# Out-projections in fp16 halves, scaled by powers of two found on chip

## The chip, the cores and the metric

One core of a Trainium2 chip. The metric is the device time of one launch in microseconds, as a median of runs. The profile is one further execution, recorded by the hardware profiler: TensorE (PE, with its weight loads apart as PEld), VectorE (DVE), ScalarE (ACT), GpSimd (POOL), and SyncE (SP), which issues every DMA here.

## The reference

A perceiver layer on `x` (16 x 64 x 1024, so 1024 tokens of width 1024) and a context of which the first 64 rows of each batch count, all in fp32:

```python
x = x + xattn(layernorm(x), ctx, Wq, Wkv_expand, Wout)          # 16 heads of 64, causal, ... @ Wout.T
x = x + attn(layernorm(x), w_qkv, b_qkv, w_fc, b_fc)            # one k and v head, causal, ... @ w_fc + b_fc
x = x + ffn(layernorm(x), W_fc, W_proj)                         # ternary weights, relu squared, rms norm
```

The two out-projections, `out @ Wout.T` and `out @ w_fc`, are what the change is about. Each multiplies a 1024 x 1024 result of attention with a 1024 x 1024 weight.

## The kernel before, in words

Every engine has its own hand-written, in-order program; they meet at semaphores. SP's program is one queue: a wait in it holds every DMA behind it.

**Precision.** A factor of a product is held as a high and a low part, and a product is three matmuls: high x high, high x low, low x high. Before, both parts of attention's output (`ot`) and of the weights (`wpair`) are fp32r. ACT rounds the high part, DVE or POOL subtracts it for the low part.

**Cross rounds** (`cross_round(t)`, t = 1 to 7, lines 535 to 577 on PE, 1073 to 1085 on ACT). Round t projects the queries of block t with weights `wt[u]` against the resident `xt`: eight steps q(0) to q(7), one for each block k of the contraction. Between them PE places the scores of block t-1 and, from t = 2, the transposed probabilities and the value products of block t-2 (line 498, after q(4)). After q(6) it calls `next_weights(t)`: it waits until `wnat`, the one buffer of natural weights, holds block t+1, and transposes its first half; the second half follows q(7). Then come keys and values of the next block. On ACT a round is: round the kv weights, take probabilities, exponential (line 1037), `out_high` of block t-2 (line 1047, waits for the value products), `weight_high` of block t+1 twice (line 985), then the projections. On DVE the last thing in a round is `scale_probs` (lines 1368 to 1370).

**SP in the cross rounds.** Iteration t of a loop waits until weight block t-1 has been rounded and loads block t of `wq` to `wnat`, waits for the rounded kv weights of the round before and loads the next two to `kvnat`. What PE asks for in `next_weights(t)` is the load of iteration t+1.

**Out-projection** (`output_projection(p)`, p = 0 cross, p = 1 self). Eight steps; a step is half the tokens by a pair of weight blocks: 8 k x 4 token tiles x 3 products = 96 matmuls of 256 columns (line 599). The first two steps are laid among the last attention work (`output_start`). DVE's `add_step` adds the result to the residual (line 1483) and takes statistics; PE may not start step s before the addition of step s-2. For p = 0 the weights are transposed by PE; for p = 1 they are loaded in place (`natural_block` on ACT, `split_out` on POOL) and POOL also adds the bias (line 342). Two weight pairs are resident and are written in turn, so a pair's rounding waits for the step that read it last.

**Self rounds** (`self_round(t)`). As the cross rounds, but DVE also quantises one block of the FFN weights in each (lines 1432 to 1453), and POOL splits a weight block (line 324) and scales a ternary block (line 350).

The FFN behind it (lines 739 and 781) is not touched.

Of the kernel before, what the change touches and what calls it, by code (L numbers as in the profile page):

```python
# [18 lines left out]
ALU = mybir.AluOpType  # L19
# [8 lines left out]
P = 128  # L28
# [67 lines left out]
def perceiver_layer(nc, x, ctx, wq, wkv, wout, wqkv, bqkv, wfc, bfc, w1, w2, out):  # L96
# [17 lines left out]
    with es:  # L114
# [39 lines left out]
        ot = [at("ot_hi", OT, [P, NB, T], F32R), at("ot_lo", OT + 32768, [P, NB, T], F32R)]  # L154
# [8 lines left out]
        ctxnat = at("ctxnat", OT + 16384, [P, BP, C], F32)  # L163

# [15 lines left out]
        wpair = [at("wpair0", WB + 4096, [P, 2, 2, KD, P], F32R), at("wpair1", XT + 32768, [P, 2, 2, KD, P], F32R)]  # L180
        wt = [[wpair[0][:, u, part] for part in range(2)] for u in range(2)]
# [34 lines left out]
        x_spilled = sem("x_spilled")  # L216
        kdup_in, out_done = sem("kdup_in"), sem("out_done")
# [41 lines left out]

        turned_in = {}  # L260
# [20 lines left out]
        def out_weights(b):  # L281

            return [wpair[(b // 2) % 2][:, b % 2, part] for part in range(2)]
# [10 lines left out]
        def _(pool):  # L294
# [59 lines left out]
            def split_out(t):  # L354
                split_low(out_weights(t), wnat, t + 5 * NB + 2)

            for b in range(2, NB + 2):
                split_low(wt[b % 2], wnat, b + (4 * NB + 2))
                if b > 2:
                    scale_ternary(b - 3, (b + 1) % 2)  # L360
# [30 lines left out]
        def _(pe):  # L391
            banks, spare = Banks(), Banks()

            def transpose_group(blocks, ident_of=ident, view=lambda t: t):
# [6 lines left out]
                return b, n  # L401

# [181 lines left out]
            cross_round(1, 1, False)  # L584
            for t in range(2, NB):
                cross_round(t, t % 2, True)

# [4 lines left out]
            def output_step(p, step, *ks):  # L592

                pair, half = step // 2, step % 2
                for k in ks:
                    for i in range(4 * half, 4 * half + 4):
                        part = pj[half][(i % 4) // 2][:, (i % 2) * WIDE:(i % 2 + 1) * WIDE]
                        for op, wp in ((0, 0), (0, 1), (1, 0)):
                            last = nc.tensor.matmul(part, ot[op][:, k, i * P:(i + 1) * P],  # L599
                                                    wpair[pair % 2][:, :, wp, k, :],  # L600
# [126 lines left out]
            self_round(1, 1, False)  # L727
            for t in range(2, NB):
# [76 lines left out]
        def _(sp):  # L805
# [20 lines left out]
            with sp.Fori(1, NB) as t:  # L826
# [4 lines left out]
                load_w(kvnat[:, 1, :], rows_of(wkv, t + NB), kvnat_in)  # L831
            def load_wout(t):
# [144 lines left out]
        def _(act):  # L977
            banks, spare, proj = Banks(), Banks(), Count()

            def round_high(dst, dim, done, in_spare=False):  # L980
# [4 lines left out]
                nc.scalar.activation(dst, src, ACT.Copy).then_inc(done, 1)  # L985
# [58 lines left out]
            def out_high(p, t):  # L1044
                act.wait_ge(pv_done, t + (NB * p + 1))
                for two in range(2):
                    nc.scalar.activation(out_part(0, t, two), sc[two][:, :].rearrange("p (b q) -> p b q", b=BP),
                                         ACT.Copy).then_inc(o_hi, 1)
# [24 lines left out]
            def cross_round(t, u, attend):  # L1073
# [11 lines left out]
                take_projection(u, vT, v_ready)  # L1085

# [533 lines left out]
```

## Time and profile before

| what | us |
|---|---|
| median of 3 runs (1067.58 to 1071.2) | 1069.48 |
| profiled execution, its own time | 1069.13 |
| its span, first to last instruction | 1067.3 |
| PE busy in it | 1028.6 (96%) |
| DVE, ACT, POOL busy | 656.2, 477.1, 298.5 |

A row of the timeline gives start, duration, engine, line, operation, output <- input, shape, count, and in brackets the idle time ahead of it with the one who ended it. Matmuls overlap: one lasts longer than the distance to the next, so their cost is read from start to start.

### The profile page before, as it was taken

How to read it: one execution, taken by the hardware profiler on the slowest of the kernel's cores; microseconds unless marked ns; L12 is line 12 of the kernel's file. 1: busy time of each engine (PE TensorE's matmuls, PEld its weight loads, DVE VectorE, ACT ScalarE, POOL GpSimd, SP SyncE). 2: the span in 40 equal slices, each digit the busy share in tenths (PEclk: the TensorE clock that was granted, in tenths of full speed). 3: DMA queues.
4: the chain of work that ended last, by engine and by line, in shares of the span. 5: the costliest groups of instructions: out<-in, count | busy, mean ns of one | idle time of the engine just before them, and what ended most of it. 6: DMA issues, size and time to landing. Idle time of an engine off the chain costs nothing.

```text
span 1067.3 us, 18833 instructions
## 1 busy us (share of the span) xinstructions
PE 1028.6 (96%) x7836; PEld 717.0 (67%) x7836; DVE 656.2 (61%) x1063; ACT 477.1 (45%) x808; POOL 298.5 (28%) x153
## 2 busy tenths in 40 slices
PE   4799999999999999999998999999999999999998
PEld 4688888799998777789997444444444545454543
DVE  5535444444333699766965979889987675655501
ACT  3333343420114343431314677878789534454420
POOL 2100000000022222346613465565556222222200
PEclk9899999999999999999999999999999999999999
DMA  8010111024206422335315233233334444546441
GB/s 256 6 55 31 31 34 46 27 90 162 60 1 211 134 65 86 99 115 184 101 68 227 103 125 128 100 119 115 106 126 146 132 140 146 195 160 197 145 141 40
DMA packets 78787, 118.91 MB, mean 111 GB/s; under 512 B 5552, under 2 KB 50608, under 8 KB 78448
## 3 DMA queue, kind: packets, MB, share of 16 engines
q1 hardware_dynamic: 78704, 117.72, 33.6%
q8 instruction: 62, 1.02, 0.4%
q14 instruction: 21, 0.17, 0.1%
HBM read 88.08 MB, written 29.36 MB: 110 GB/s over the span
## 4 chain that ended last, share of the span: by engine, by line
PE 85%; DVE 10%; ACT 2%; issue 1%; POOL 1%; DMA 1%; SPq 0%; DVEq 0%; ACTq 0%; POOLq 0%
PE pj L781 21%; PE pj L739 19%; PE pj L421 18%; PE pj L599 16%; PE tr L399 7%; PE sc L498 1%; PE sc L475 1%; PE sc L408 1%; DVE wb L1435 1%; DMA ctxnat<-in_ctx 1%; DVE gsq L1439 1%; DVE gsum L1432 1%; DVE xt_lo L1295 1%; DVE sm L1352 1%; DVE sm L1361 1%
## 5 line engine op out<-in xcount | busy, mean ns | idle before, releaser
L781 PE MATMUL pj<-hsplit,ternT 128*128 128x512 f16 x1024 | 225.9, 379 | 0.0
L350 POOL TENSOR_TENSOR wb<-wb,gscale 128x1024 bf16<-128x1024 bf16 x64 | 122.5, 1914 | 241.7 <-DVE wb L1437 241.7
L599 PE MATMUL pj<-wpair,ot_hi 128*128 128x256 f32 x1024 | 188.2, 285 | 1.6 <-DVE xd L1483 1.5
L781 PEld LDWEIGHTS pj<-hsplit,ternT 128*128 128x128 bf16 x1024 | 99.7, 98 | 114.1
L599 PEld LDWEIGHTS pj<-wpair,ot_hi 128*128 128x128 f32 x1024 | 159.2, 192 | 2.7 <-DVE xd L1483 1.7
L421 PE MATMUL pj<-xt_hi,wpair 128*128 128x512 f32 x512 | 157.2, 408 | 1.9 <-DVE xt_lo L1295 1.9
L739 PE MATMUL pj<-xf_hi,ternT 128*128 128x512 f16 x512 | 154.5, 381 | 0.0
L739 PE MATMUL pj<-xf_lo,ternT 128*128 128x512 f16 x512 | 154.5, 381 | 0.0
L599 PE MATMUL pj<-wpair,ot_lo 128*128 128x256 f32 x512 | 144.8, 283 | 0.0
L1123 ACT ACTIVATE turned<-tr,up 128x128 bf16<-128x128 bf16 x256 | 69.6, 383 | 110.0 <-PE tr L399 110.0
L1432 DVE TENSOR_REDUCE gsum<-wb 128x16 f32<-128x1024 bf16 x64 | 77.7, 1214 | 59.4 <-ACT wb L1108 51.0
L421 PEld LDWEIGHTS pj<-xt_hi,wpair 128*128 128x128 f32 x512 | 92.4, 191 | 20.4 <-issue 2.1
L599 PEld LDWEIGHTS pj<-wpair,ot_lo 128*128 128x128 f32 x512 | 98.0, 191 | 0.0
L336 POOL TENSOR_TENSOR acc<-acc,sq 128x1024 f32<-128x1024 f32 x32 | 85.3, 2666 | 35.4 <-ACT sq L1236 35.3
L739 PEld LDWEIGHTS pj<-xf_lo,ternT 128*128 128x128 bf16 x512 | 50.3, 98 | 60.6 <-issue 1.1
L739 PEld LDWEIGHTS pj<-xf_hi,ternT 128*128 128x128 bf16 x512 | 49.3, 98 | 55.4 <-issue 1.6
L421 PE MATMUL pj<-xt_lo,wpair 128*128 128x512 f32 x256 | 80.6, 397 | 0.0
L1435 DVE TENSOR_TENSOR wb<-wb,ginv 128x1024 bf16<-128x1024 bf16 x64 | 78.4, 1225 | 2.2
L1548 DVE TENSOR_TENSOR hsplit<-hq,hsplit 128x1024 f16<-128x1024 f32 x32 | 63.3, 1979 | 26.6 <-ACT hsplit L1232 26.1
L324 POOL TENSOR_TENSOR swt_lo<-swnat,swt_hi 128x1024 fp32r<-128x1024 f32 x1 | 2.4, 2410 | 256.0 <-ACT swt_hi L1156 256.0
L324 POOL TENSOR_TENSOR wpair<-wnat,wpair 128x1024 fp32r<-128x1024 f32 x16 | 38.9, 2432 | 115.4 <-ACT wpair L1101 115.4
L1108 ACT ACTIVATE wb<-wf 128x1024 bf16<-128x1024 f32 x64 | 68.2, 1065 | 4.1 <-DMA wf<-in_L_ffn_W_proj 3.7
(135 smaller groups left out, 1379.6 us busy)
## 6 DMA issues: line engine op xcount, KB each, us to landing
wf<-in_L_ffn_W_fc SPq DMA_DIRECT2D x32, 512.0 KB, 3.6
ternary_kept<-turned SPq DMA_DIRECT2D x64, 256.0 KB, 2.0
ternT<-ternary_kept SPq DMA_DIRECT2D x64, 256.0 KB, 2.7
wf<-in_L_ffn_W_proj SPq DMA_DIRECT2D x32, 512.0 KB, 4.1
xs<-in_x SPq DMA_DIRECT2D x2, 2048.0 KB, 13.8
wnat<-in_L_xattn_Wq SPq DMA_DIRECT2D x8, 512.0 KB, 3.2
wnat<-in_L_xattn_Wout SPq DMA_DIRECT2D x8, 512.0 KB, 3.3
xs<-in_x SPq DMA_DIRECT2D x4, 1024.0 KB, 10.5
```

The lines of the kernel that those rows point to most:

```text
L336: nc.gpsimd.tensor_tensor(acc[:, :], acc[:, :], sq[:, :], ALU.add).then_inc(acc_done, 1)
L350: nc.gpsimd.tensor_tensor(part, part, gscale[u][:, :].unsqueeze(2).to_broadcast([P, GR, GROUP]), ALU.mult).then_inc(tern_ready, 1)
L399: last = nc.tensor.transpose(view(tr[b])[:, m * P:(m + 1) * P], src, ident_of[:, :])
L421: last = nc.tensor.matmul(pj[s][n][:, :], w[wp][:, k, :], m[mp][:, k, n * BANK:(n + 1) * BANK], start=(k == 0 and wp == mp), stop=(k == kn ...
L599: last = nc.tensor.matmul(part, ot[op][:, k, i * P:(i + 1) * P], wpair[pair % 2][:, :, wp, k, :], start=(k == 0 and op == wp and i % 2 == ...
L739: last = nc.tensor.matmul(pj[u][n][:, :], ternT[c % RING][:, k, :], xf[part][:, k, n * BANK:(n + 1) * BANK], start=(k == 0 and part == 0), ...
L781: last = nc.tensor.matmul(pj[s][n][:, :], ternT[q][:, k, :], hsplit[:, blk, part, n * BANK:(n + 1) * BANK], start=(blk == 0 and part == 0) ...
L1108: nc.scalar.activation(wb[c % 3][:, :], wf[c % 2][:, :], ACT.Copy).then_inc(wb_ready, 1)
L1123: last = nc.scalar.activation(turned[c % 2][:, k, :], src[:, k * P:(k + 1) * P], ACT.Copy, scale=up2[:, blk:blk + 1])
L1432: link(nc.vector.tensor_reduce(gsum[:, :], w, AX_X, ALU.add, apply_absolute_value=True))
L1435: link(nc.vector.tensor_tensor(w, w, ginv[:, :].unsqueeze(2).to_broadcast([P, GR, GROUP]), ALU.mult))
L1548: nc.vector.tensor_tensor(hsplit[:, c, 1, :], hq[u][:, :], hsplit[:, c, 0, :], ALU.subtract).then_inc(h_low, 1)
```

## The change

`ot` and the out-projection weights become fp16 high and low parts. fp16 has a narrow range, so each is multiplied by a power of two before rounding (`o_up` for attention's output, `ow_up` for the weights) and the sum by the inverse (`y_down`) when DVE adds it to the residual. The powers are found on chip: a bound of the values from sums of squares of the context and the value weights (`value_bound`), or from the largest value (`self_bounds`); a bound of the weights from the sum of squares of each row. For the last, SP loads all of `wout` and `w_fc` once more, 16 blocks of 512 KB, through one buffer `scan`, and ACT squares each in the cross rounds (`scan_square`). A sum over partitions is one small matmul (`bound_sums`) with all-ones weights. The halves take less room, so all eight weight blocks have a place (`owt`) and the wait of a pair for its last reader goes.

The core of the diff, with what is new on each queue:

```diff
-        ot = [at("ot_hi", OT, [P, NB, T], F32R), at("ot_lo", OT + 32768, [P, NB, T], F32R)]
+        ot = [at("ot_hi", OT, [P, NB, T], F16), at("ot_lo", OT + 16384, [P, NB, T], F16)]
+        owt = [at(f"owt{pair}", OT + 32768 + 8192 * pair, [P, 2, 2, KD, P], F16) for pair in range(4)]
...
+        def scans_in(t):
+            return 3 if t in (5, 6) else 2
...
             def split_out(t):
-                split_low(out_weights(t), wnat, t + 5 * NB + 2)
+                hi, lo = out_weights(t)
+                pool.wait_ge(scaled, 3)
+                pool.wait_ge(w_hi, t + 5 * NB + 2)
+                nc.gpsimd.tensor_scalar(wnat[:, :, :], wnat[:, :, :], ow_up[:, 1:2], None,
+                                        ALU.mult).then_inc(out_scaled, 1)
+                pool.wait_ge(out_scaled, t + 1)
+                nc.gpsimd.tensor_tensor(lo, wnat[:, :, :], hi, ALU.subtract).then_inc(w_split, 1)
...
             cross_round(1, 1, False)
+            bound_sums(2, 1)
             for t in range(2, NB):
                 cross_round(t, t % 2, True)
+                if t == 5:
+                    bound_sums(1, 2)
...
-            with sp.Fori(1, NB) as t:
+            load_w(wvnat[:, :, :], wkv[NB * P:2 * NB * P, :].rearrange("(t p) c -> p t c", p=P), wv_in)
+
+            def load_scan(i):
+
+                wait_if(sp, scan_done, i)
+                load_w(scan[:, :], rows_of(wout if i < NB else wfc, i % NB), scan_in)
+
+            scans = 0
+            for t in range(1, NB):
                 sp.wait_ge(w_hi, t * 2)
                 load_w(flat, rows_of(wq, t), wnat_in)
                 sp.wait_ge(kv_hi, t * 2)
                 load_w(kvnat[:, 0, :], rows_of(wkv, t), kvnat_in)
                 load_w(kvnat[:, 1, :], rows_of(wkv, t + NB), kvnat_in)
+                if t == 1:
+                    sp.wait_ge(xn_ready, TT)
+                for _ in range(scans_in(t)):
+                    load_scan(scans)
+                    scans += 1
...
+            def scan_square(i):
+                act.wait_ge(scan_in, 16 * (i + 1))
+                nc.scalar.activation(scan[:, :], scan[:, :], ACT.Square,
+                                     accum_out=scanned[:, i:i + 1]).then_inc(scan_done, 1)
...
                 exponentials(0, t - 1)
                 if attend:
+                    if t == 2:
+                        act.wait_ge(scaled, 1)
                     out_high(0, t - 2)
-                weight_high(1 - u, 0)
-                weight_high(1 - u, 1)
+                first = sum(scans_in(r) for r in range(1, t))
+                scan_square(first)
+                scan_square(first + 1)
+                if t < NB - 1:
+                    weight_high(1 - u, 0)
+                    weight_high(1 - u, 1)
+                else:
+                    act.wait_ge(scaled, 2)
+                    out_weight_high(0)
                 take_projection(u, qT, q_ready)
                 take_projection(1 - u, kT, k_ready)
+                if scans_in(t) > 2:
+                    scan_square(first + 2)
...
+            def largest_square(src, arrived, col):
+
+                dve.wait_ge(arrived, 16)
+                link(nc.vector.tensor_tensor(src[:, :, :], src[:, :, :], src[:, :, :], ALU.mult))
+                link(nc.vector.reduce_sum(each[:, :], src[:, :, :], AX_X))
+                link(nc.vector.reduce_max(largest[:, col:col + 1], each[:, :], AX_X))
...
+            def value_bound():
+
+                largest_square(ctxnat, ctx_in, 0)
+                largest_square(wvnat, wv_in, 1)
+                told(bounds_ready, 1)
+                take_sums(2)
...
             cross_round(1, 1, False)
-            with rounds(dve, 1, NB // 2, banks.per(16) + [(step, 6), (wh, 4), (kh, 4), (oh, 4)]) as r:
-                for u in range(2):
-                    cross_round(r * 2 + u, u, True)
+            value_bound()
+            for t in range(2, NB):
+                cross_round(t, t % 2, True)
+                if t == 5:
+                    weight_bound()
...
                     for b in range(4, NB):
-                        if b % 2 == 0:
-                            act.wait_ge(y_full, STEPS + b - 2)
                         natural_block(b)
...
-                        last = nc.vector.tensor_tensor(part, pj[half][n][:, :].rearrange("p (a c) -> p a c", a=2),
-                                                       part, ALU.add)
+                        last = nc.vector.scalar_tensor_tensor(part, pj[half][n][:, :].rearrange("p (a c) -> p a c", a=2),
+                                                              y_down[:, p:p + 1], part, ALU.mult, ALU.add)
...
                 if attend:
-                    out_low(t - 2)
+                    out_low(1, t - 2)
                     banks.skip(1)
+                else:
+                    self_scales()
                 quantise(t - 1, 1 - u, True)
```

## Rows read from the trace of the kernel before

**Rows 1.** Busy time by stretch: cross rounds, first out-projection (columns in the header).

```profile
core 0: us, PE busy (x) PEld busy (x) DVE busy (x) ACT busy (x) POOL busy (x), PEclk, DMA share, GB/s
40.00:213.00 173.00, 171.66 (x1658) 139.91 (x1659) 73.62 (x100) 65.47 (x118) 0.00 (x0) 0.99 0.11 35
213.00:316.00 103.00, 102.98 (x967) 101.97 (x966) 38.66 (x85) 15.98 (x25) 9.53 (x6) 1.00 0.26 82
```

**Rows 2.** Timeline of PE in the first out-projection.

```profile
235.01 0.40 PE L599 MATMUL pj<-wpair,ot_hi 128*128 128x256 f32 x2
...
235.37 0.40 PE L599 MATMUL pj<-wpair,ot_hi 128*128 128x256 f32 x2
```

**Rows 3.** Timeline of PE in the second half of the FFN, 16-bit operands.

```profile
904.25 0.61 PE L399 MATMUL tr<-identb,wb 128*128 128x128 bf16 x8
904.70 7.07 PE L781 MATMUL pj<-hsplit,ternT 128*128 128x512 f16 x32
911.61 0.61 PE L399 MATMUL tr<-identb,wb 128*128 128x128 bf16 x8
```

**Rows 4.** Timeline of PE in cross round 2.

```profile
73.85 0.71 PE L421 MATMUL pj<-xt_hi,wpair 128*128 128x512 f32 x2
...
83.85 1.16 PE L498 MATMUL sc<-pT,vnat 64*64 64x64 f32 x64
...
87.81 0.60 PE L399 MATMUL tr<-ident,wnat 128*128 128x128 f32 x4
```

**Rows 5.** Timeline of ACT, end of round 1 and middle of round 2.

```profile
67.75 0.60 ACT L985 ACTIVATE wpair<-tr 128x512 fp32r<-128x512 f32 x1 [1.23 <-PE tr L399]
...
85.18 1.09 ACT L1047 ACTIVATE ot_hi<-sc 128x512 f32 x2 [0.22 <-PE sc L498]
```

**Rows 6.** Timeline of SP: the weight load for round 2, two loads in succession.

```profile
68.53 0.33 SPq L807 DMA_DIRECT2D wnat<-in_L_xattn_Wq  x1
...
343.13 1.11 SPq L807 DMA_DIRECT2D wf<-in_L_ffn_W_fc  x2
```

**Rows 7.** DMA view: median us to landing; then the two loads from 343.13.

```profile
wnat<-in_L_xattn_Wq SPq DMA_DIRECT2D x8, 512.0 KB, 3.2
...
wf<-in_L_ffn_W_fc SPq DMA_DIRECT2D x1, 512.0 KB, 5.6
...
wf<-in_L_ffn_W_fc SPq DMA_DIRECT2D x1, 512.0 KB, 6.3
```

**Rows 8.** Groups by form: shapes, xcount | busy us, mean ns | idle before.

```profile
L1228 ACT ACTIVATE hq<-hq 128x1024 f32<-128x1024 f32 x32 | 33.8, 1057 | 1.0
...
L1361 DVE TENSOR_TENSOR sm<-sm,rowmax 128x1024 f32<-128x1024 f32 x16 | 20.0, 1249 | 0.6
L1360 DVE TENSOR_REDUCE rowmax<-sm 128x16 f32<-128x1024 f32 x16 | 19.4, 1215 | 0.3
...
L1440 DVE TENSOR_REDUCE bound<-gsq 128x1 f32<-128x16 f32 x32 | 5.4, 170 | 1.1
```

**Rows 9.** Timeline of DVE, its last instruction of cross round 1.

```profile
70.52 1.22 DVE L1370 TENSOR_TENSOR probs<-probs,rinv 128x1024 f32<-128x1024 f32 x1
```

**Rows 10.** Busy time by stretch, two stretches at half clock (columns as in rows 1).

```profile
26.76:33.59 6.83, 3.42 (x16) 3.45 (x17) 5.96 (x19) 1.99 (x4) 3.05 (x3) 0.50 0.00 1
40.41:43.83 3.42, 3.42 (x9) 2.65 (x9) 0.00 (x0) 0.41 (x1) 0.00 (x0) 0.50 0.00 0
```

**Rows 11.** Timeline of PE at two waits, and a value product of the self rounds.

```profile
40.16 0.97 PE L421 MATMUL pj<-xt_hi,wpair 128*128 128x512 f32 x2 [1.93 <-DVE xt_lo L1295]
...
373.82 1.16 PE L498 MATMUL sc<-pT,vself 64*64 64x64 f32 x64 [0.69 <-DVE pT L1378]
...
505.63 0.50 PE L599 MATMUL pj<-wpair,ot_hi 128*128 128x256 f32 x2 [1.45 <-DVE xd L1483]
```

**Rows 12.** Timeline of DVE in self round 2 and self out-projection, with POOL there.

```profile
369.37 1.29 DVE L1352 TENSOR_TENSOR sm<-sc,mask 128x512 f32<-128x512 f32 x2
...
515.54 4.48 DVE L1433 TENSOR_SCALAR gscale<-gsum 128x16 bf16<-128x16 f32 x1
...
515.36 4.62 POOL L342 TENSOR_TENSOR xd<-xd,bias_wide 128x2048 f32<-128x2048 f32 x1
```

More of the change, by code:

```diff
@@ L163, in perceiver_layer @@
         ctxnat = at("ctxnat", OT + 16384, [P, BP, C], F32)
+        wvnat = at("wvnat", OT + 24576, [P, NB, C], F32)
+        scan = at("scan", SCR + 16384, [P, D], F32)
+        scanned = at("scanned", CONST + 3776, [P, 2 * NB], F32)
+        largest = at("largest", CONST + 3840, [P, 2], F32)
+        each = at("each", CONST + 3872, [P, NB], F32)
+        sums = at("sums", CONST + 3904, [P, 2], F32)
+        expo2 = at("expo2", CONST + 3936, [P, 2], I32)
+        field = at("field", CONST + 3968, [P, 2], I32)
+        powers = at("powers", CONST + 4000, [P, 8], F32)
+        o_up, ow_up, y_down, downs = [powers[:, 2 * i:2 * i + 2] for i in range(4)]
         xs = at("xs", SCR, [P, TT, D], F32)
@@ L281, in out_weights @@
         def out_weights(b):
-            return [wpair[(b // 2) % 2][:, b % 2, part] for part in range(2)]
+            return [owt[b // 2][:, b % 2, part] for part in range(2)]
         STEPS = NB
@@ L401, in transpose_group, with bound_sums @@
                 return b, n
+            def bound_sums(width, n):
+                pe.wait_ge(bounds_ready, n)
+                b, k = banks.next()
+                wait_if(pe, tr_free[b], k - 1)
+                nc.tensor.matmul(tr[b][:, 0:width], ones[:, 0:1].to_broadcast([P, P]), largest[:, 0:width],
+                                 start=True, stop=True).then_inc(tr_full[b], 1)
             def spare_group(blocks):
@@ L727, in _ @@
             self_round(1, 1, False)
+            bound_sums(2, 3)
             for t in range(2, NB):
@@ L1206, in self_round @@
                     take_ternary(t - 2)
+                else:
+                    banks.skip(1)
             to_bf16(0)
@@ L1299, in f32, with out_weight_low @@
                 return ap.bitcast(F32)
+            def out_weight_low(b):
+                for g in range(2):
+                    hi, lo = [part[:, 4 * g:4 * g + 4, :] for part in out_weights(b)]
+                    bank_of, _n = banks.next()
+                    wh.add()
+                    dve.wait_ge(w_hi, wh.now())
+                    nc.vector.scalar_tensor_tensor(lo, tr[bank_of][:, :].rearrange("p (a c) -> p a c", a=4), ow_up[:, 0:1],
+                                                   hi, ALU.mult, ALU.subtract).then_inc(tr_free[bank_of], 1)
@@ new lines, in weight_scale, with weight_bound @@
+            def weight_scale(p):
+                link(nc.vector.tensor_scalar(expo2[:, 0:1], sums[:, 0:1].bitcast(I32), 24, None, ALU.logical_shift_right))
+                power(ow_up[:, p:p + 1], expo2[:, 0:1], -1.0, 204.0)
+                power(downs[:, 1:2], expo2[:, 0:1], 1.0, 50.0)
+                link(nc.vector.tensor_tensor(y_down[:, p:p + 1], downs[:, 0:1], downs[:, 1:2], ALU.mult))
+            def weight_bound():
+                dve.wait_ge(scan_done, NB)
+                link(nc.vector.reduce_sum(largest[:, 0:1], scanned[:, 0:NB], AX_X))
+                told(bounds_ready, 2)
+                take_sums(1)
+                weight_scale(0)
+                told(scaled, 2)
```

108 lines of the change are left out of this document (78 added, 30 removed).

## The prediction

> **What bounds the kernel now.** I read the busy times by stretch first. In the cross rounds PE works 171.66 of 173 us and in the first out-projection 102.98 of 103 [rows 1]: nothing else is late there, so a matmul made shorter is time won, and a wait of PE is time lost, one for one. Then PE's timeline, from start to start, for the price of a matmul; then the queues around one cross round (PE, ACT, SP, DVE), because the change puts new work on three of them; last the stretches with a low granted clock.
>
> **The gain: fp16 in the out-projections.** Three matmuls of 256 fp32r columns take 235.37 - 235.01 = 0.36 us, 120 ns each [rows 2]. No 16-bit matmul of 256 columns is in the trace, but two neighbours are: 8 of 128 columns in 904.70 - 904.25 = 0.45 us, 56 ns, and 32 of 512 columns in 911.61 - 904.70 = 6.91 us, 216 ns [rows 3]. Each has a weight load of its own, so the loads don't bound either. Straight between them, 256 columns take 56 + 160 x 128/384 = 109.3 ns. The gain is 10.7 ns x 768 = 8.2 us for each projection, between 0 (it stays at 120) and twice as much.
>
> The Trainium skill, "TensorE: Matmul & The Clock Gate", section "Back-to-back issue gap", has a stream of load and matmul pairs at about 81 ns for 128 columns and 131 ns for 512. By that rule 256 columns would take some 98 ns (an estimate between its two figures), and both projections together would gain 34 us. The rows differ from it, 216 ns for 512 columns, and so does the sum.
>
> In the first projection all 8.2 us are PE's. DVE's scaled low parts and additions have 38.66 of 103 us to themselves [rows 1], and lie beside. In the second PE already waits 1.45 us for DVE's addition before step 3 [rows 11], so what step 2 gains (96 x 10.7 ns = 1.0 us) only lengthens that wait. There POOL gets a second operation per weight block, and DVE's small operations wait for POOL: one on 16 elements lasted 4.48 us, and ended with POOL's addition of the bias, at 520.0 [rows 12]. I take 1.8 us for that (0 to 4) and keep 8.2 - 1.0 - 1.8 = 5.4.
>
> The Trainium skill, "GPSIMD Engine Reference", section "1. Specifications", says that GpSimd's interfaces to SBUF are shared with VectorE, and contend with some of VectorE's modes. By that rule the eight added POOL operations speak against the change; the 4.48 us row agrees.
>
> The wait of a weight pair for its last reader goes, and is worth nothing: PE shows no wait for weights in the first projection [rows 1], and what it waits for in the second is DVE. Gain: 13.6 us.
>
> **The price: what stands ahead of a weight load in SP's queue.** This is the largest term. PE asks in round t, after q(6), for the weights of block t+1. Before, SP issued that load at 68.53 for round 2 [rows 6], right behind ACT's rounding, which ended at 67.75 + 0.60 = 68.35 [rows 5], 0.18 us; PE wanted it at 87.81 [rows 4], 19 us later. Now SP's iteration t ends with two `scan` loads through one buffer, and the load PE wants stands behind the second. The second waits for ACT's square of the first, and in ACT's program that square stands in round t behind `out_high`, which waits for the value products that PE starts at 83.85 [rows 4]. In the times of round 2:
> - ACT ends `out_high` at 85.18 + 1.09 = 86.27 [rows 5]. A Square of 128x1024 takes 1.06 us [rows 8]: 87.33. (That it also sums, and that `out_high` reads a scale, is in no row; up to 0.2 us each, in the range.)
> - SP issues the second scan load at 87.33 + 0.18 = 87.51 and the weight load right behind. A lone load of 512 KB lands in 3.2 us [rows 7]. Of two in succession the second was issued some 0.7 us behind the first (both issues fill 1.11 us [rows 6]) and landed 6.3 us after its issue against 5.6 [rows 7]: 1.4 us later. The weights land at 87.51 + 3.2 + 1.4 = 92.1.
> - PE wanted them at 87.81 and waits 4.3 us. Behind it stand q(7), the second half of the weights and the products of keys and values; all of the round moves.
>
> In rounds 5 and 6 a third scan load stands ahead, which waits for the square of the second: that lands at 90.7, is squared by 91.8, and the third and the weights land by 91.8 + 0.2 + 3.2 + 1.4 = 96.6, a wait of 8.7 us. In round 7 what waits is the first block of `wout`. Round 1 has no value products, but its square stands behind the exponential, at about the same distance; I take it as the others. Sum: 5 x 4.3 + 2 x 8.7 = 38.9 us. The other new loads and waits on SP lie beside: the kv weights behind are wanted a round later.
>
> **`value_bound`, between rounds 1 and 2.** PE's `bound_sums` waits for DVE to square and sum 128x2048 twice. At 1024 elements a tensor-tensor takes 1.25 us and a reduction 1.22, at 16 elements 0.17 [rows 8]; doubled less what is fixed, 2.35 + 2.28, and 0.17 for the maximum: 4.8, twice 9.6 us. DVE begins at the end of its round 1, 70.52 + 1.22 = 71.74 [rows 9]; PE ended that round at 73.85 [rows 4]. PE waits 9.6 - 2.1 = 7.5 us. The nine tiny operations behind (0.2 us each) lie under q(0) and q(1) of round 2. `weight_bound` behind round 5 has no large operation and no wait.
>
> **The clock.** PE was idle 1.93 us ahead of 40.16 [rows 11], and from 40.41 to 43.83 the granted clock was 0.50 (1.2 GHz) with PE busy all the time [rows 10]: 1.7 us lost. In the other stretch, 26.76 to 33.59, it was at 0.50 for 6.83 us, half of that idle [rows 10]: again 1.7 us. The wait of 1.45 us at 505.63 cost nothing more [rows 11]. The seven waits for weights and the one for `value_bound` are all longer than 1.93 us: 8 x 1.7 = 13.6 us, from 0 (no fall) to 27 (twice as long, as the longer stretch, but busy).
>
> **`self_scales`.** In self round 1 DVE takes 13 linked small operations of 0.2 us, one wait for PE's sum (about 1 us), and some waiting for POOL beside it (how long that can get is in [rows 12]), ahead of a quantisation. DVE had no idle time there: its mask of round 2 at 369.37 [rows 12] shows none, and PE already waited 0.69 us for its copy at 373.82 [rows 11]. So what DVE gets, PE loses: 4 us (0 to 6).
>
> **Sum.** 38.9 + 7.5 + 13.6 + 4 - 13.6 = 50.4 us. The profiled execution took 1069.13 us, 0.35 less than the median of 1069.48, which is inside the runs' spread. 1069.1 + 50.4 = 1119.5, rounded to 1120.
>
> **Rivals.**
> - *The weight loads stay covered* (not slower). If ACT's square ran ahead of `out_high`, it would have to end by 87.81 - 4.6 - 0.2 = 83.0 in the times of round 2; from there on PE waits for nothing. What is left is 1069.1 - 13.6 + 7.5 + 1.7 + 4 = 1068.7. For it speaks that ACT is busy only 65 of 173 us [rows 1], so there is room. Against it: ACT works in order, and `out_high` cannot end before the value products that start at 83.85. 0.08, half of it beyond 0.3% below.
> - *The clock does not fall* at these waits: 1120 - 13.6 = 1106. Two rows of two speak against it. 0.12.
> - *The clock stays low longer*, twice 1.7 us a wait: 1120 + 13.6 = 1133. The longer stretch was half idle, which is why I take 1.7. 0.13.
> - *fp16 does not shorten a matmul* of 256 columns, that is, the change does not do what it says: 1120 + 13.6 = 1133. Against it stand both neighbours [rows 3]. 0.06.
> - *Matmuls of the out-projections follow closer than their neighbours of 128 and 512 columns*: at 22 ns less each instead of 10.7 the gain is 17 us larger, 1103. Against it stand the 216 ns of 512 columns [rows 3]. 0.02. The Trainium skill's "TensorE: Matmul & The Clock Gate", section "Back-to-back issue gap", is the rule that would make it so.
>
> **How the numbers follow.** My case has 0.59, the rivals the rest. The range takes in the clock from no fall (1106) to double (1133); with a self round that costs nothing and loads 0.4 us closer together at nine places it reaches down to 1098, with sums of ACT at nine squares and 3 us more in the self stage up to 1138. A measurement of this kernel can tell about 0.3% from no change (3 us). Faster by more has 0.04, within it 0.04, slower 0.92.
>
> **What would show it.** Right: seven waits of PE in the cross rounds, at the transposes of `wnat`, put down to the DMA of `wnat`, of some 4 us in five and 9 in two; one of 7 to 8 us at a small matmul after round 1, put down to DVE; after each a stretch of 0.50 of some 3.4 us; in the out-projections a distance of 109 ns between matmuls; a wait of some 4 to 5 us at the value products of self round 2. Wrong: no such waits (SP's queue is then not what holds the loads), or waits without the low clock, or a distance of 120 ns.

## The result, and the profile after

The changed kernel takes 1129.91 us (median of 4 runs, 1129.23 to 1131.46) against 1069.62 of the kernel before in the same runs: a ratio of 1.0569, 95% interval 1.0554 to 1.0583. Its profiled execution has a span of 1128.4 us against 1067.3, so 61.1 us are to be found.

Stages are cut at the first matmul of each, on PE. This is where the time went, beside the terms of the forecast:

| stage | before, us | after, us | change | forecast |
|---|---|---|---|---|
| cross rounds | 173.0 | 236.8 | +63.8 | 38.9 + 7.5 + 13.6 = +60.0 |
| first out-projection | 102.5 | 94.4 | -8.1 | -8.2 |
| self rounds | 110.5 | 118.0 | +7.5 | +4 |
| second out-projection | 101.8 | 100.5 | -1.4 | -5.4 |
| the rest | 579.5 | 578.7 | -0.8 | 0 |

Busy time by stretch, the same four stages (columns as in rows 1):

```profile
40.04:276.86 236.82, 189.07 (x1664) 151.99 (x1665) 86.82 (x127) 83.88 (x150) 0.00 (x0) 0.88 0.17 59
276.86:371.31 94.45, 94.15 (x962) 83.80 (x960) 40.20 (x84) 17.39 (x25) 9.40 (x6) 1.00 0.28 89
409.62:527.58 117.96, 107.05 (x1328) 85.31 (x1327) 99.42 (x148) 48.62 (x62) 35.52 (x17) 0.97 0.25 75
527.58:628.04 100.46, 95.69 (x960) 83.07 (x960) 72.89 (x124) 23.22 (x25) 62.80 (x23) 0.95 0.40 124
```

PE, which had worked 171.66 of 173 us in the cross rounds [rows 1], is now idle for 47.8 of 236.8, and its clock is granted at 0.88 on the mean. In the first out-projection it still never waits.

The transposes of `wnat`, and the GpSimd operations of `split_out`, in the groups by form (columns as in rows 8):

```profile
L425 PE MATMUL tr<-ident,wnat 128*128 128x128 f32 x128 | 24.0, 326 | 39.4 <-DMA wnat<-in_L_xattn_Wq 35.1 <-DMA wnat<-in_L_xattn_Wout 4.1 <-ACT vnat L1041 0.2
...
L375 POOL TENSOR_SCALAR wnat<-wnat,powers 128x1024 f32<-128x1024 f32 x8 | 22.9, 2864 | 28.0 <-ACT owt L1178 28.0
...
L378 POOL TENSOR_TENSOR owt<-wnat,owt 128x1024 f16<-128x1024 f32 x8 | 17.0, 2129 | 0.7
```

The seven waits for weights are in the first row: 35.1 us for blocks of `Wq` and 4.1 for the first of `Wout`. Five of them are of 4.2 to 4.6 us and two of 9.0 and 9.2 (from start to start, less one matmul): 40.3 us. Two of the seven, and the other new waits, in PE's timeline:

```profile
87.74 0.59 PE L434 MATMUL tr<-largest,ones 128*128 128x2 f32 x2 [7.25 <-DVE mark L1406]
...
108.04 0.86 PE L425 MATMUL tr<-ident,wnat 128*128 128x128 f32 x4 [4.31 <-DMA wnat<-in_L_xattn_Wq]
...
199.75 0.47 PE L425 MATMUL tr<-ident,wnat 128*128 128x128 f32 x1 [9.02 <-DMA wnat<-in_L_xattn_Wq]
...
298.93 0.27 PE L636 MATMUL pj<-owt,ot_lo 128*128 128x256 f16 x1
...
300.24 0.27 PE L636 MATMUL pj<-owt,ot_lo 128*128 128x256 f16 x1
...
433.07 1.99 PE L532 MATMUL sc<-pT,vself 64*64 64x64 f32 x64 [3.92 <-DVE pT L1535]
...
527.58 0.39 PE L636 MATMUL pj<-owt,ot_hi 128*128 128x256 f16 x2 [2.64 <-POOL owt L378]
...
570.06 0.61 PE L636 MATMUL pj<-owt,ot_hi 128*128 128x256 f16 x2 [4.42 <-DVE xd L1643]
```

Between 298.93 and 300.24 lie 12 matmuls, 109 ns each, against 120 [rows 2]. The wait of 4.42 us at 570.06 stands where PE waited 1.45 before [rows 11], at step 3 of the second projection. The one at 527.58, ahead of that projection's first matmul, is new.

How the load that PE wants in round 2 got late, on ACT and SP (rows 5 and 6 show the same places before):

```profile
100.91 1.27 ACT L1098 ACTIVATE ot_hi<-sc,powers 128x512 f16<-128x512 f32 x2 [0.19 <-PE sc L532]
102.07 1.06 ACT L1107 ACTIVATE scan<-scan 128x1024 f32<-128x1024 f32 x1
103.01 0.20 ACT L1107 ACTIVATION_READ_ACCUMULATOR scan<-scan 128x1 f32 x1
...
103.24 0.33 SPq L845 DMA_DIRECT2D scan<-in_L_xattn_Wout  x1
103.61 0.43 SPq L845 DMA_DIRECT2D wnat<-in_L_xattn_Wq  x1
```

`out_high` ends, the square behind it ends, its sum is read out, SP issues the second scan load and then the weights, at 103.61. PE begins with them at 108.04, 4.4 us later.

The stretches at half clock: two of the eight behind the eight waits of the cross rounds, the sum of all eight, then those of the self rounds and the second projection (columns as in rows 1):

```profile
108.34:111.75 3.41, 3.41 (x13) 2.73 (x12) 0.69 (x1) 0.60 (x1) 0.00 (x0) 0.50 0.47 154
193.68:203.92 10.24, 4.17 (x15) 3.49 (x15) 0.69 (x1) 1.50 (x3) 0.00 (x0) 0.50 0.35 130
sum 51.22, PE 32.33 PEld 26.95 DVE 9.76 ACT 9.84 POOL 0.00; mean PE 4.04 PEld 3.37 DVE 1.22 ACT 1.23 POOL 0.00
...
432.61:439.44 6.83, 6.37 (x75) 5.28 (x76) 6.13 (x10) 2.17 (x3) 0.00 (x0) 0.50 0.00 0
528.18:531.60 3.42, 3.42 (x19) 2.36 (x17) 0.42 (x1) 1.06 (x1) 2.18 (x1) 0.50 0.77 241
569.14:575.97 6.83, 5.91 (x32) 4.42 (x33) 6.45 (x16) 0.57 (x1) 2.96 (x3) 0.50 0.25 77
```

Work done at 0.50 takes about twice as long (three matmuls of 256 columns 0.64 us from start to start at 528.30, 0.33 at 541.12), so about half of PE's busy time there is lost: 32.33 / 2 = 16.2 us in the cross rounds. With the waits, 40.3 + 7.45, that makes 63.9 us, where this stage grew by 63.8. In the other three stretches 15.70 / 2 = 7.9 us are lost; in the same two stages before there was one such stretch, 1.7 us lost:

```profile
422.71:426.12 3.41, 3.41 (x35) 2.71 (x28) 3.34 (x5) 1.09 (x2) 0.00 (x0) 0.50 0.02 5
```

### The profile page after: what moved, and what is told of

It is laid out like the page before. It is cut to its first block, busy times and chain, and to the rows that moved or that the text cites. A ratio compares the mean times of both kernels' runs of the same rounds, so it can differ in the third digit from the quotient of the medians.

```text
span 1128.4 us, 18752 instructions
## 1 busy us (share of the span) xinstructions
PE 1033.5 (92%) x7842; PEld 693.6 (61%) x7842; DVE 683.2 (61%) x1107; ACT 498.7 (44%) x840; POOL 320.0 (28%) x161
## 4 chain that ended last, share of the span: by engine, by line
PE 81%; DVE 9%; DMA 4%; ACT 3%; issue 1%; POOL 1%; SPq 0%; DVEq 0%; POOLq 0%; ACTq 0%
PE pj L819 20%; PE pj L777 18%; PE pj L455 18%; PE pj L636 14%; PE tr L425 8%; DMA wnat<-in_L_xattn_Wq 2%; PE sc L532 2%; PE sc L509 1%; ACT scan L1107 1%; DVE wb L1598 1%; PE sc L442 1%; ACT ot_hi L1098 1%; DVE xt_lo L1370 1%; DMA ctxnat<-in_ctx 1%; DMA scan<-in_L_attn_w_fc 1%
## 5 line engine op out<-in xcount | busy, mean ns | idle before, releaser
L636 PE MATMUL pj<-owt,ot_hi 128*128 128x256 f16 x1024 | 173.6, 276 | 7.7 <-DVE xd L1643 4.8
L455 PE MATMUL pj<-xt_hi,wboth 128*128 128x512 f32 x512 | 164.8, 424 | 1.9 <-DVE xt_lo L1370 1.9
L636 PE MATMUL pj<-owt,ot_lo 128*128 128x256 f16 x512 | 141.6, 277 | 0.0
L636 PEld LDWEIGHTS pj<-owt,ot_hi 128*128 128x128 f16 x1024 | 100.2, 99 | 21.7 <-DVE xd L1643 4.7
L455 PEld LDWEIGHTS pj<-xt_hi,wboth 128*128 128x128 f32 x512 | 97.0, 201 | 21.2 <-issue 2.1
L1598 DVE TENSOR_TENSOR wb<-wb,ginv 128x1024 bf16<-128x1024 bf16 x64 | 87.5, 1367 | 2.2
L455 PE MATMUL pj<-xt_lo,wboth 128*128 128x512 f32 x256 | 84.3, 412 | 0.0
L1711 DVE TENSOR_TENSOR hsplit<-hq,hsplit 128x1024 f16<-128x1024 f32 x32 | 66.3, 2071 | 23.9 <-ACT hsplit L1307 23.4
L1299 ACT ACTIVATE hq<-pj,down 128x512 f32<-128x512 f32 x64 | 40.6, 685 | 45.4 <-PE pj L777 43.3
L425 PE MATMUL tr<-ident,wnat 128*128 128x128 f32 x128 | 24.0, 326 | 39.4 <-DMA wnat<-in_L_xattn_Wq 35.1
```

Of the source, the lines that this page charges most:

```text
L425: last = nc.tensor.transpose(view(tr[b])[:, m * P:(m + 1) * P], src, ident_of[:, :])
L455: last = nc.tensor.matmul(pj[s][n][:, :], w[wp][:, k, :], m[mp][:, k, n * BANK:(n + 1) * BANK], start=(k == 0 and wp == mp), stop=(k == kn ...
L1598: link(nc.vector.tensor_tensor(w, w, ginv[:, :].unsqueeze(2).to_broadcast([P, GR, GROUP]), ALU.mult))
L1711: nc.vector.tensor_tensor(hsplit[:, c, 1, :], hq[u][:, :], hsplit[:, c, 0, :], ALU.subtract).then_inc(h_low, 1)
```

## The experiments

Four runs take the cross rounds apart: three in which each move stands on top of the one before, and one of the changed kernel that is to price the clock.

**Loads first.** In each round SP issues the weight load of the next round ahead of the second scan load. Nothing else moves.

```diff
...
-            for t in range(1, NB):
-                sp.wait_ge(w_hi, t * 2)
-                load_w(flat, rows_of(wq, t), wnat_in)
...
-                for _ in range(scans_in(t)):
-                    load_scan(scans)
-                    scans += 1
...
+            load_wq(1)
+            load_kv(1)
+            sp.wait_ge(xn_ready, TT)
+            scans = 0
+            for t in range(1, NB):
+                load_scan(scans)
+                if t + 1 < NB:
+                    load_wq(t + 1)
+                else:
+                    load_wout(0)
+                for i in range(1, scans_in(t)):
+                    load_scan(scans + i)
+                scans += scans_in(t)
+                if t + 1 < NB:
+                    load_kv(t + 1)
...
```

> SP issues the weight load that PE wants in round t ahead of the second scan load of that round; everything else is as in the changed kernel. Theory 1 (the weight load is held in SP's queue by a scan load that waits for ACT): the seven waits of PE for the weights (4.3 to 9.2 us, 40.3 us in all) go, and with them their stretches of low clock, some 12 us; ACT still has both squares and the wait for the second load ahead of its rounding, so a new wait of about 1.3 us a round at the products of keys and values takes their place: 1129.9 - 40.3 - 12 + 9 = 1087 us. Theory 2 (the waits come from ACT's squares or from the added DMA bytes themselves): the order of the queue changes little, 1120 to 1130 us.

Measured: 1086.74 us, ratio 1.0157 (1.0128 to 1.0187). The cross rounds take 193.2 us instead of 236.8, and the seven waits at `wnat` are gone, in the groups by form:

```profile
L425 PE MATMUL tr<-ident,wnat 128*128 128x128 f32 x128 | 18.6, 273 | 0.3 <-ACT vnat L1054 0.3
```

So the place of the load in SP's queue, and not the added traffic, held PE: the same bytes are still moved. In each round a wait of 0.95 to 1.4 us came up at the products of keys and values, for ACT, which has both squares ahead of taking the queries (`qT`). At `bound_sums` the wait stays; PE's timeline, and the stretch of low clock there (columns as in rows 1):

```profile
84.51 0.59 PE L434 MATMUL tr<-largest,ones 128*128 128x2 f32 x2 [8.29 <-DVE mark L1419]
```

```profile
78.78:89.02 10.24, 4.51 (x14) 3.73 (x15) 6.99 (x16) 0.65 (x2) 0.00 (x0) 0.50 0.01 2
```

**Squares late.** The run before, and ACT makes the second square behind the projection of the keys and the third at the end of the round.

```diff
                 scan_square(first)
-                scan_square(first + 1)
...
                 take_projection(1 - u, kT, k_ready)
-                if scans_in(t) > 2:
-                    scan_square(first + 2)
+                scan_square(first + 1)
                 take_values(0)
                 take_projection(u, vT, v_ready)
+                if scans_in(t) > 2:
+                    scan_square(first + 2)
```

> As e1, and ACT's second square of a round stands behind the keys' projection, the third at the round's end. Theory 1: the 1.3 us a round go as well, 1077 us; left are the wait for value_bound and what the self stage loses. Theory 2: the squares are all still there, so nothing over 10 us is gained on the changed kernel, if theirs is the time.

Measured: 1080.1 us, ratio 1.0095 (1.0065 to 1.0125); cross rounds 185.7. The waits of about a microsecond are gone, but two new ones of 1.1 and 1.5 us stand in rounds 6 and 7 at the transposes of the key and value weights, whose load stands behind the third scan load of the round before. They are 2.6 of the 3.1 us by which the expected 1077 is missed.

**Bound early.** The run before, and DVE squares and sums the context and the value weights ahead of cross round 1 instead of behind it.

```diff
             def value_bound():

-                largest_square(ctxnat, ctx_in, 0)
-                largest_square(wvnat, wv_in, 1)
                 told(bounds_ready, 1)
...
             norm_low(0)
+            largest_square(ctxnat, ctx_in, 0)
+            largest_square(wvnat, wv_in, 1)
             weight_low(1, 0)
```

> As e2, and DVE squares and sums the context and the value weights ahead of cross round 1, where it was idle for some 11 us; only the small operations stay behind round 1. If the 7.45 us wait at the first small matmul is DVE's work and nothing else: 7.4 us and the stretch of low clock behind it (3 us) go, 1077 - 10.5 = 1066 us. If the wait was for the matmul or its buffer: as e2.

Measured: 1068.49 us, ratio 0.9995 (0.9983 to 1.0007). The wait at `bound_sums` and the low clock behind it are gone: 11.6 us, where 10.5 were expected. The stage is close to where it was before the change, 176.4 against 173 us, by its row:

```profile
40.30:216.66 176.36, 172.85 (x1664) 140.43 (x1665) 86.57 (x127) 82.74 (x150) 0.00 (x0) 0.99 0.23 79
```

So the three moves gave back 43.2 + 6.6 + 11.6 = 61.4 us, and all but 3.4 us of what the change lost in the cross rounds is gone.

**Fill.** The changed kernel, with matmuls that compute nothing of use in the waits, so that PE is busy in most of each: 15 ahead of five loads, 34 ahead of two and 28 ahead of `bound_sums`.

```diff
...
             def next_weights(t):

+                if t > 0:
+                    pe.wait_ge(v_ready, t)
+                    fill(1 - t % 2, 34 if t in (5, 6) else 15)
                 pe.wait_ge(wnat_in, t * 16 + 32)
...
             cross_round(1, 1, False)
+            pe.wait_ge(k_ready, 2)
+            fill(0, 28)
             bound_sums(2, 1)
```

> The changed kernel, with PE kept at work in the waits: 15 matmuls of 512 columns (3.4 us) ahead of the wait for weights in rounds 1 to 4 and 7, 34 (7.7 us) in rounds 5 and 6, 28 (6.4 us) ahead of the wait for value_bound; their results are not used. Theory of the clock (an idle PE is granted half the clock behind each of the eight waits, about 15 us in all): the loads land when they did, no stretch of 0.50 in the cross rounds, 1129.9 - 14 = 1116 us. If the waits alone make the difference: 1130 us within 2.

Measured: 1114.43 us, ratio 1.0416 (1.0386 to 1.0446), 15.5 us under the changed kernel. The cross rounds take 222.4 us instead of 236.8; these 14.4 us are the clock's there, against 16.2 by the rows at 0.50, and the other 1.1 came up elsewhere. The matmuls ahead of a load, in PE's timeline:

```profile
100.04 3.56 PE L600 MATMUL pj<-xt_hi 128*128 128x512 f32 x15
104.87 0.66 PE L425 MATMUL tr<-ident,wnat 128*128 128x128 f32 x4 [1.27 <-DMA wnat<-in_L_xattn_Wq]
105.28 0.71 PE L455 MATMUL pj<-xt_hi,wboth 128*128 128x512 f32 x2
```

The weights come as late as before (in round 2, 4.8 us behind the end of PE's useful work, 4.5 in the changed kernel), but the stage holds no stretch at 0.50 any more behind these waits. The theory of the clock stands.

**Pool one.** The changed kernel, but ACT scales each block of `w_fc` in place, and GpSimd only subtracts. This and the next run aim at the self rounds and the second projection, where the forecast had missed most.

```diff
-                nc.scalar.activation(out_weights(b)[0], wnat[:, :, :], ACT.Copy, scale=ow_up[:, 1:2]).then_inc(w_hi, 1)
+                nc.scalar.activation(wnat[:, :, :], wnat[:, :, :], ACT.Copy, scale=ow_up[:, 1:2]).then_inc(out_scaled, 1)
+                act.wait_ge(out_scaled, b + 1)
+                nc.scalar.activation(out_weights(b)[0], wnat[:, :, :], ACT.Copy).then_inc(w_hi, 1)
...
-                pool.wait_ge(scaled, 3)
                 pool.wait_ge(w_hi, t + 5 * NB + 2)
-                nc.gpsimd.tensor_scalar(wnat[:, :, :], wnat[:, :, :], ow_up[:, 1:2], None,
-                                        ALU.mult).then_inc(out_scaled, 1)
-                pool.wait_ge(out_scaled, t + 1)
```

> Changed kernel, but ScalarE scales the weight block of the second projection in place and GpSimd does the subtraction alone, as it does no scaling in the first projection. Theory 1 (GpSimd's scaling, 2.85 us a block, is what took the second projection's gain): the wait of 2.85 us of TensorE at the first matmul of the second projection's step 2 (524.66) goes, and with GpSimd's lumps halved the add of step 3 comes earlier, so the wait of 4.58 us at 565.37 falls to the 1.6 us of the kernel before and the low clock behind it (6.8 us at 0.50) goes with it: 2.8 + 3.0 + 3 to 4, and one of the two other falls perhaps: 1129.9 - 8 = 1122. Theory 2 (VectorE's own adds and norms bound the second projection): the 2.85 goes and comes back at step 3: within 1.5 us of 1129.9.

(The wait that this calls step 2's is ahead of the projection's first matmul.) Measured: 1125.19 us, ratio 1.0519 (1.0499 to 1.0539): 4.7 us back, between the two theories. The wait for GpSimd is gone, the one at step 3 is not, and two others took the place of the first. PE, DVE and POOL in the timeline:

```profile
523.56 0.63 PE L421 MATMUL tr<-ident,probs 128*128 128x128 f32 x4 [2.01 <-ACT turned L1194]
524.02 0.38 PE L632 MATMUL pj<-owt,ot_hi 128*128 128x256 f16 x2
...
538.00 1.09 PE L421 MATMUL tr<-ident,probs 128*128 128x128 f32 x8 [1.51 <-DVE probs L1525]
...
567.76 0.39 PE L632 MATMUL pj<-owt,ot_hi 128*128 128x256 f16 x2 [3.97 <-DVE xd L1641]
...
555.41 3.62 DVE L1594 TENSOR_SCALAR gscale<-gsum 128x16 bf16<-128x16 f32 x1
...
550.00 9.00 POOL L359 TENSOR_TENSOR xd<-xd,bias_wide 128x2048 f32<-128x2048 f32 x2
```

The wait of 2.01 us for ACT, which does the scaling now, was 0.92 us in the changed kernel, and the one of 1.51 us for DVE wasn't there (DVE's operation took 3.16 us beside GpSimd's subtraction, which began at 534.74; it had taken 1.45). PE's waits in these stages are only 0.4 us shorter in sum. The low clock gave more: PE was busy at 0.50 for 9.88 us instead of 15.70, so 2.9 us came back. Of that 1.7 us lie behind the wait at the value products, which is ahead of the move and as long as it was (3.98 us), so they aren't the move's.

An operation of DVE on 16 elements took 3.62 us and ended at 559.03, as GpSimd's two additions of the bias ended at 559.00. In the changed kernel, whose additions began 1.9 us later against the start of DVE's lump, it was this:

```profile
557.26 1.08 DVE L1596 TENSOR_SCALAR gscale<-gsum 128x16 bf16<-128x16 f32 x1
...
558.67 5.21 DVE L1598 TENSOR_TENSOR wb<-wb,ginv 128x1024 bf16<-128x1024 bf16 x1
...
553.79 9.00 POOL L359 TENSOR_TENSOR xd<-xd,bias_wide 128x2048 f32<-128x2048 f32 x2
```

The first ended at 558.34, 0.03 us behind the first of the two additions; the second, which takes 1.22 us when it is free, ended 1.08 us behind the other, which ended at 562.79. So the wait that the scaling made has for the most part moved; the additions are the candidate for the one at step 3.

**Self early.** The changed kernel, but PE sums the bounds ahead of self round 1 and DVE makes the scales a round earlier.

```diff
+            bound_sums(2, 3)
             pe.wait_ge(kdup_in, 16)
             self_round(1, 1, False)
-            bound_sums(2, 3)
...
-                else:
-                    self_scales()
                 quantise(t - 1, 1 - u, True)

             self_bounds()
+            self_scales()
```

> Changed kernel, but the bounds of the self projection are formed ahead of self round 1 and VectorE works out the scales a round earlier. Theory 1 (the small chain of VectorE that works out the scales holds the value products of self round 2): the wait of 4.08 us at 428.77 goes back to the 0.85 of the kernel before, and the low clock behind it (6.8 us at 0.50 at 432.61) goes: 3.2 + 3.4 = 6.6, so 1123.3. Theory 2 (the self rounds are bound by VectorE's quantising, and the chain only moves): the same microseconds show up at the value products of round 1 or a later round, within 2 us of 1129.9.

Measured: 1129.76 us, ratio 1.0573 (1.0555 to 1.0591). Nothing is won, as theory 2 had it. In PE's timeline the wait at the value products fell to 0.68 us idle, so the chain had made it, as theory 1 says; and another came up at the sum of the bounds. PE, and DVE behind that sum:

```profile
407.76 0.35 PE L434 MATMUL tr<-largest,ones 128*128 128x2 f32 x2 [2.23 <-ACT vself L1041]
...
430.82 1.16 PE L532 MATMUL sc<-pT,vself 64*64 64x64 f32 x64 [0.68 <-DVE pT L1534]
...
408.22 0.16 DVE L1400 COPY sums<-tr 128x2 f32<-128x2 f32 x1 [10.27 <-PE tr L434]
```

DVE had been idle for 10.27 us there: PE's new wait is put down to ACT's copy of the values (`vself`), which frees the bank that the sum goes to, and not to DVE. So these microseconds came back for another reason than the one theory 2 gives.

The norm ahead, the self rounds and the second projection together take 256.1 us, against 256.7 in the changed kernel and 255.6 to 256.8 in the four runs of the cross rounds, whose program is the same there.

**All five, and key and value weights first.** The first kernel joins the moves of bound early, pool one and self early. The second also issues the load of the key and value weights ahead of the third scan load.

```diff
-                for i in range(1, scans_in(t)):
+                load_scan(scans + 1)
+                if t + 1 < NB:
+                    load_kv(t + 1)
+                for i in range(2, scans_in(t)):
                     load_scan(scans + i)
                 scans += scans_in(t)
-                if t + 1 < NB:
-                    load_kv(t + 1)
```

> The three moves of the earlier runs (weight loads ahead of the second scan load; the second and third square later on ScalarE; VectorE's bounds of the values ahead of round 1), 1068.5 together, with the two of this call. If each cost stands by itself: 1068.5 - 8 - 6.6 = 1054. If the gains of this call are only moved (VectorE bounds both places): 1066 to 1069.

> As the run with all five moves, and the load of the key and value weights stands ahead of the third scan load in rounds 5 and 6. The waits of 1.05 and 1.44 us at the transposes of those weights in rounds 6 and 7 go: 2 us under the run before. If the third scan load then comes too late for its square, as it has no other work of TensorE behind it in the round, nothing is given back.

Measured: 1063.7 us, ratio 0.9949 (0.9932 to 0.9966), and 1061.61 us, ratio 0.9924 (0.9907 to 0.9941). The first lies between its two theories, 4.8 us under bound early; that is as much as pool one gained, so self early gave nothing that shows here either. The second is 2.1 us lower, as expected, and the two waits of rounds 6 and 7 are gone. It is 0.8% under the kernel before; its cross rounds take 173.8 us, where they took 173.0, and the second row is its second projection:

```profile
41.48:215.29 173.81, 172.45 (x1664) 140.59 (x1665) 86.55 (x127) 82.48 (x150) 0.00 (x0) 0.99 0.23 80
...
463.92:562.54 98.62, 92.78 (x961) 81.57 (x959) 69.52 (x125) 30.37 (x32) 44.49 (x17) 0.98 0.40 126
```

That projection still takes 98.6 us where the first takes 94.4.

**Bias earlier.** GpSimd's four additions of the bias one weight block earlier, in the changed kernel and in the best one.

```diff
+            add_bias(0)
             split_out(2)
-            add_bias(0)
+            add_bias(1)
             split_out(3)
-            add_bias(1)
             add_bias(2)
...
-                if b == 5:
+                if b == 4:
                     add_bias(3)
```

> Changed kernel, but GpSimd's four additions of the bias each stand one weight block earlier (0, 1 and 2 ahead of, not behind, the scaling of blocks 2 and 3; 3 one round earlier). Theory 1 (the wait of 4.58 us of TensorE at step 3 of the second projection is VectorE held up by GpSimd's two additions in a row, 553.79 to 562.79: VectorE's multiplication by ginv took 5.21 us instead of 1.22 and ended 1.08 us behind them): with only one addition beside VectorE's lump, ending at about 558.3, that multiplication takes 1.22 us, the wait falls to about 0.6, and the low clock behind it (6.8 us at 0.50) goes: 1129.9 - 4.0 - 3.4 = 1122.5. Theory 2 (VectorE has that much work of its own there, and only the place of the wait changes): one of the later steps waits as much, 1128 to 1131.

> The run with six moves (1061.6), with the same shift of GpSimd's additions of the bias. Theory 1: VectorE's operation on 16 elements behind the adds of step 2 took 3.62 us there and ended with GpSimd's addition; it falls to 0.17, the wait of 4.13 us at step 3 to about 0.7, and the low clock behind it goes: 1061.6 - 3.4 - 1.7 to 3.4 = 1055.5. Theory 2: as in the run before, no gain, 1060 to 1063.

Measured: 1136.49 us, ratio 1.0628 (1.0599 to 1.0656), and 1069.35 us, ratio 0.9994 (0.9979 to 1.001). Both are slower than the same kernels without the move, by 6.6 and 7.7 us, and neither theory had that. POOL and PE of the first:

```profile
555.33 4.51 POOL L359 TENSOR_TENSOR xd<-xd,bias_wide 128x2048 f32<-128x2048 f32 x1 [8.46 <-DMA xd<-residual_spill]
...
564.96 0.61 PE L636 MATMUL pj<-owt,ot_hi 128*128 128x256 f16 x2 [8.62 <-POOL owt L378]
```

The addition needs the residual that SP reloads, and one block earlier it isn't there. GpSimd waits 8.46 us in order (7.76 in the second kernel), with the weights that PE needs behind it. The move put a DMA wait into the queue; it didn't test what it was meant to.

**Bias later.** So the other way: additions 1, 2 and 3 each behind a weight block of their own.

```diff
             split_out(3)
-            add_bias(1)
-            add_bias(2)
...
-                if b == 5:
-                    add_bias(3)
+                if b < 7:
+                    add_bias(b - 3)
```

> Changed kernel, but GpSimd's additions of the bias 1, 2 and 3 each stand behind a weight block of their own (4, 5, 6) instead of two in a row behind block 3. Moving them earlier had cost 6.6 us, as GpSimd waited for the reload of the residual; later, the reload is long there, and VectorE needs the sums of addition 1 only at 583. Theory 1 (VectorE is held by GpSimd's additions): the multiplication by ginv that took 5.21 us and the operation on 16 elements ahead of it that took 1.08 fall to 1.22 and 0.17, the wait of 4.58 us at step 3 falls under 1 us and the low clock behind it (6.8 us at 0.50, 3.4 lost) goes: 1129.9 - 4 - 3.4 = 1122.5. Theory 2 (VectorE is late at step 3 by its own work, GpSimd only takes the blame): the wait stays above 3 us, or comes back at the next steps, whose sums now wait for GpSimd: 1128 to 1131.

> The run with six moves (1061.6) with the same later additions of the bias. Theory 1: VectorE's operation on 16 elements that took 3.62 us falls to 0.17, the wait of 4.13 us at step 3 to about 0.7, and the low clock behind it goes: 1061.6 - 3.4 - 1.7 to 3.4 = 1055.5. Theory 2: 1060 to 1063.

Measured: 1131.06 us, ratio 1.0577 (1.0559 to 1.0594), and 1065.8 us, ratio 0.9966 (0.9951 to 0.9981); the second is slower than the same kernel without the move (0.9924). The first has the time of theory 2, though DVE runs freely where theory 1 says so. DVE, POOL and PE of it:

```profile
558.19 0.18 DVE L1594 TENSOR_SCALAR gscale<-gsum 128x16 bf16<-128x16 f32 x1
...
558.69 1.23 DVE L1596 TENSOR_TENSOR wb<-wb,ginv 128x1024 bf16<-128x1024 bf16 x1
...
568.90 3.45 DVE L1594 TENSOR_SCALAR gscale<-gsum 128x16 bf16<-128x16 f32 x1
...
567.80 4.52 POOL L359 TENSOR_TENSOR xd<-xd,bias_wide 128x2048 f32<-128x2048 f32 x1
574.90 1.90 POOL L367 TENSOR_TENSOR wb<-wb,gscale 128x1024 bf16<-128x1024 bf16 x1 [2.58 <-DVE wb L1598]
576.77 2.85 POOL L375 TENSOR_SCALAR wnat<-wnat,powers 128x1024 f32<-128x1024 f32 x1
579.70 2.12 POOL L378 TENSOR_TENSOR owt<-wnat,owt 128x1024 f16<-128x1024 f32 x1
...
581.88 0.61 PE L634 MATMUL pj<-owt,ot_hi 128*128 128x256 f16 x2 [4.38 <-POOL owt L378]
```

With no addition beside it the lump of step 0 runs freely (0.18 and 1.23 us, where the changed kernel had 1.08 and 5.21), and the wait at step 3 is gone, as theory 1 says. But the addition at 567.80 holds DVE's next lump until 572.35; GpSimd, in order, waits for DVE at 574.90; the weights of a later step come at 581.8; and PE waits for them as long as it had waited at step 3, and for later ones 1.54 us more at 608.29. That the wait comes back at a later step is what the second half of theory 2 says; but it names DVE's sums, and here the weights came late. In the second kernel the addition ran from 501.35 to 505.85 and held another small operation of DVE from 501.45 to 505.88, ahead of the addition of DVE that step 3 waits for, and there PE waited 4.95 us. So in the second projection DVE and GpSimd hold each other, and the wait goes where the addition goes.

## Why the prediction was right or wrong

**Direction and main mechanism: right.** SP's queue made seven waits, and loads first took them away. The terms came out as 40.3 us (38.9 forecast), `value_bound` 7.45 (7.5), the first projection -8.1 (-8.2), the matmul 109 ns (109.3).

**The clock: right mechanism, wrong size and too few places.** In the cross rounds it cost 16.2 us by the rows and 14.4 by the fill run, not 13.6. A stretch of 3.4 us each was forecast; the eight are 3.4 to 10.2 us long, 51.2 in all. Most of what they are longer is idle, so the bill grew less than the stretches. And the step counted no fall in the self rounds and the second projection, where 7.9 - 1.7 = 6.2 us were lost.

**The second out-projection: mis-sized.** The step put GpSimd's second operation and the longer wait at step 3 at 1.8 + 1.0 us. Against the kernel before, PE lost 2.8 us more ahead of the first matmul (in the table this falls to the self rounds, as stages are cut at that matmul), 0.51 - 0.26 = 0.25 at step 2 and 4.58 - 1.61 = 3.0 at step 3 (all from start to start): 6.0. GpSimd's operation takes 2.86 us a block. Without it 4.7 us came back, but by the traces little of that as shorter waits. What makes the wait at step 3 is GpSimd's additions of the bias beside DVE's lump, and no run found a place for them where PE doesn't wait.

**`self_scales`: 4 us forecast, a wait of 4.08 against 0.85 found.** Self early showed that the chain makes this wait. The step's reason, that what DVE gets PE loses, holds in self round 2; a round ahead DVE was idle, and PE lost 2.2 us there for ACT.

By these rows the two stages lose 3.2 (`self_scales`) + 6.0 + 6.2 - 0.2 (another wait of the self rounds is shorter) and gain 8.2: 7.0 us, where 6.1 was measured and -1.4 forecast. What makes the 0.9 us between stays open; taking half of PE's busy time at 0.50 is a little too much, as the fill run shows. This is 7.5 us of the 10.6 that the sum was short by the two profiled executions, the cross rounds are 3.8, and the rest of the kernel gave 0.7 back.

**The rivals.** "The weight loads stay covered" names the cure as well: 1068.7 was worked out for it with `value_bound` still paid, and the order that covers them, with the squares moved too, came to 1080.1 with that wait, to 1068.49 without. The clock that doesn't fall (1106) is refuted by the rows and the fill run. The clock that stays low twice as long was nearest to the time (1133) and half right: the stretches were nearly twice as long, 51.2 against 27 us, but not busy throughout. The other two fell with the 109 ns.

## What to carry to other kernels

A new load that waits for anything belongs behind the loads that the bound engine will ask for: moving one load in SP's program gave back 43 of the 60 us. Where PE is the bound, price each new wait twice, once as idle time and once as about half of PE's busy time in the low-clock stretch behind it, where there is one, in every stage that gets a wait. And when a wait goes, look for where its time comes back: in pool one, self early and both moves of the bias it stood at another place, for another engine. Before an operation goes to GpSimd, look at what DVE does beside it and what stands behind it in both queues, since they hold each other.

## What was not expected of the hardware

- GpSimd's scaling of 128x1024 in place took 2.86 us; its operation of the same shape with two scalars, not in place, takes 1.20. Why isn't shown.
- Small operations of DVE end with GpSimd's addition wherever that is put: 3.62 us (ending 0.03 us behind it), 3.45 (0.03) and 4.43 (0.03), as the row of 4.48 had done before [rows 12]. The Trainium skill, "SBUF — State Buffer", section "SBUF: two separate sides", says that GpSimd and those operations of VectorE that use both ports or have two inputs in SBUF take a shared port pair as an exclusive lock for a whole instruction, and that the other is blocked fully. These rows agree.
- Behind waits of 8 to 9 us the stretch at 0.50 was 10.24 us long, and it began during the wait (193.68, with PE idle until 199.75), so that part of it was free.
- The same wait was not always followed by the same stretch. Behind the wait of 3.92 to 3.98 us at the value products of self round 2 it was 6.83 us long in the changed kernel, loads first and bound early, and 3.41 in squares late, fill, pool one and the two moves of the bias in the changed kernel. Behind the wait of 1.93 us ahead of the cross rounds the clock fell in all profiled executions but one, self early. So two traces can differ by 1.7 us or so in a stage whose program is the same.
